# Self-attention scores in fp32 from four row tiles of TensorE, with the first pass's causal mask added on VectorE

**Profiler page.** How to read it: one execution, slowest core, us unless ns; L and a number is a source line. 1 busy time by engine, 2 the same in 40 slices (tenths; PEclk the granted TensorE clock), 3 DMA queues, 4 the chain that set the end, 5 groups by cost and what they waited for, 6 DMA issues and landing times. The chain is left out here.

```text
span 2187.9 us, 28819 instructions
## 1 busy us (share of the span) xinstructions
PE 1853.9 (85%) x8960; PEld 1074.6 (49%) x8960; DVE 1604.1 (73%) x4000; ACT 1071.5 (49%) x2744; POOL 625.0 (29%) x952
## 2 busy tenths in 40 slices
PE   6999999999997699999989989798897300699997
PEld 3354444544435366666744434575444100376675
DVE  3877868768743378888754888665888699699995
ACT  2466666667673265556623877342333300245443
POOL 5123232132110012112100450142323003367775
PEclk8899999999999799999989999899999555799999
DMA  8435154055010700000000000003001100000000
GB/s 187 86 58 89 30 85 84 9 98 85 2 59 20 228 2 1 1 1 1 1 1 0 0 0 0 20 0 94 1 18 30 25 0 21 16 15 15 15 16 20
DMA packets 57054, 78.53 MB, mean 36 GB/s; under 512 B 21332, under 2 KB 46283, under 8 KB 53195
## 3 DMA queue, kind: packets, MB, share of 16 engines
q1 hardware_dynamic: 52075, 73.83, 16.1%
q10 hardware_dynamic: 4832, 2.92, 0.5%
HBM read 49.28 MB, written 27.06 MB: 35 GB/s over the span
## 5 line engine op out<-in xcount | busy, mean ns | idle before, releaser
L554 DVE TENSOR_REDUCE nm<-banks 128x1 f32<-128x512 f32 (+3 forms) x608 | 368.8, 656 | 128.4 <-PE banks L750 103.3
L494 ACT ACTIVATE PT<-banks 128x512 f32<-128x512 f32 (+3 forms) x768 | 345.2, 493 | 189.6 <-PE banks L763 176.1
L1757 PE MATMUL banks<-XT,wguT 128*128 128x512 f32 x576 | 253.6, 603 | 8.5 <-ACT room L1749 5.0
L763 PE MATMUL banks<-Qs,XT 99*128 99x512 bf16 (+3 forms) x768 | 249.0, 331 | 10.4 <-ACT PT L494 10.1
L746 PE MATMUL banks<-XT,Qs 96*128 96x512 bf16 (+3 forms) x768 | 235.6, 338 | 20.3 <-DVE nm L554 11.0
L1208 ACT ACTIVATE Pr<-banks,nmx 128x77 f32<-128x77 f32 x512 | 159.0, 329 | 86.4 <-DVE nmx L1080 86.3
L426 POOL TENSOR_SCALAR_AFFINE_SELECT PT<-PT 128x512 f32<-128x512 f32 x128 | 81.3, 635 | 375.3 <-ACT PT L494 375.3
L1757 PEld LDWEIGHTS banks<-XT,wguT 128*128 128x128 f32 x576 | 111.3, 194 | 148.6 <-issue 133.3
L778 PE MATMUL banks<-PT,V 128*32 128x512 f32 (+3 forms) x1536 | 163.7, 498 | 0.0
L2609 PE MATMUL banks<-wguT,h_xqT 128*128 128x352 f32 x512 | 159.7, 465 | 0.1
L763 PEld LDWEIGHTS banks<-Qs,XT 99*128 99x128 bf16 x768 | 73.5, 98 | 172.9 <-ACT PT L494 121.8
(11 more groups left out here) (348 smaller groups left out, 3738.0 us busy)
## 6 DMA issues: line engine op xcount, KB each, us to landing
parts_d<-part SPq DMA_DIRECT2D x96, 128.0 KB, 2.4
Qs<-parts_d SPq DMA_DIRECT2D x96, 128.0 KB, 5.1
XT<-parts_d SPq DMA_DIRECT2D x16, 384.0 KB, 9.5
vw_d<-room SPq DMA_DIRECT2D x32, 154.0 KB
X<-in_x_dram SPq DMA_DIRECT2D x4, 1024.0 KB, 10.9
XT<-parts_d SPq DMA_DIRECT2D x16, 256.0 KB, 6.3
out_dram<-vt_xo SPq DMA_DIRECT2D x32, 128.0 KB, 1.7
D_d<-costs SPq DMA_DIRECT2D x4, 648.0 KB, 8.9
```

The costliest lines, as they stand in the source:

```text
L494: act.activation(PT[:, K % 3, h, 0:n], scores_at(G, k, h)[:, 0:n], ACT.Exp, scale=HD0 ** -0.5).then_inc(exp_done, 1)
L554: dve.tensor_reduce(out, a, AX.X, ALU.max, negate=True).then_inc(s_maxed, 1)
L763: mm = pe.matmul(o[:, 0:q1 - q0], Ks[0:ROWSM, G % NG, h, j * P:(j + 1) * P], Qs[0:ROWSM, G % NG, h, q0:q1], start=True, stop=True)
L1757: mm = pe.matmul(ps[:, m, :], env.wguT[:, c, k, m * P:(m + 1) * P], env.XT[:, c, BLK * b:BLK * b + BLK], start=c == 0, stop=c == CH - 1)
```

**Starting point.**

- time, median of 3 runs: 2192.45 us (2192.04 to 2196.69)
- profiled execution, its own time: 2189.65 us
- span of its profile: 2187.9 us
- TensorE (PE) busy: 1853.9 us, 85%
- VectorE (DVE) busy: 1604.1 us, 73%
- ScalarE (ACT) busy: 1071.5 us, 49%
- GpSimd (POOL) busy: 625.0 us, 29%
- TensorE clock granted, mean: 0.928 of full speed

**Task.**

```python
def _L0_attn_ref(x, in_proj_w, in_proj_b, out_proj_w, out_proj_b):
    qkv = x @ in_proj_w.T + in_proj_b
    q, k, v = jnp.split(qkv, 3, axis=-1)
    q = q.reshape(b, s, h, d)
    k = k.reshape(b, s, h, d)
    v = v.reshape(b, s, h, d)
    scores = jnp.einsum('bqhd,bkhd->bhqk', q, k) * d ** (-0.5)
    scores = jnp.where(_mask(s)[None, None], -jnp.inf, scores)
    attn = jax.nn.softmax(scores, axis=-1)
    ctx = jnp.einsum('bhqk,bkhd->bqhd', attn, v).reshape(b, s, e)
    return ctx @ out_proj_w.T + out_proj_b
...
x = _layernorm(x + _L0_attn_ref(x, L0_attn_in_proj_w, ...), axis=-1)
```

**Patch.**

- Queries and keys stay in fp32. The weights of the query and key projections are padded so that each head has 32 output rows (16 of the head, 16 zero; the bias gives one of the rows of the keys the value 1), so one projection makes four heads of one group of queries or of keys, and ScalarE writes it where the scores read it. The bf16 parts, the trip through DRAM and the stacking go away. There are 64 query and key projections in all instead of 32.
- A score matmul contracts over the 32 rows of its head, so the four heads of a group lie in four row tiles. Each step does two scores of heads 0 and 1 interleaved with two pieces of heads 2 and 3, then the product with V of the step before, then scores 2 and 3 with pieces 0 and 1, then the job.
- The first pass has one head per piece (768 in all instead of 608). On a chunk that holds the diagonal VectorE adds the mask and takes the minimum in one operation; on the others it keeps the reduction. The mask matmuls go away.
- The maxima are kept in fp32, in one row per head, instead of three bf16 rows.
- The first group's pieces begin after eight of the first jobs, and the rest of those jobs stand among the pieces.
- Keys and queries have two places each, by the batch's parity, and the loads of two weights of cross-attention move: `wkv` to after group 12, `wq` to after group 14.

```diff
-ROWS = 6 * HD0
-ROWSM = ROWS + 3
+HEAD_ROWS = 32
...
-PIECES = ([(0, (0, 1, 2, 3), 0, 128, 128), (1, (0, 1), 0, 256, 256), (1, (2, 3), 0, 256, 256)]
-          + [(t, (h,), 0, 128 * (t + 1), 512) for t in (2, 3) for h in range(GH)]
-          + [(t, (h,), 0, 512, 512) for t in range(4, TB) for h in range(GH)]
-          + [(4, (0, 1, 2, 3), 512, 640, 128), (5, (0, 1), 512, 768, 256), (5, (2, 3), 512, 768, 256)]
-          + [(t, (h,), 512, 128 * (t + 1), 512) for t in (6, 7) for h in range(GH)])
+KEY_CHUNKS = ([(t, 0, P * (t + 1)) for t in (3, 2, 1, 0)] + [(t, 512, P * (t + 1)) for t in (7, 6, 5, 4)] + [(t, 0, 512) for t in (4, 5, 6, 7)])
+FIRST_HEADS, LAST_HEADS = (2, 3), (0, 1)
+HEAD_ORDER = FIRST_HEADS + LAST_HEADS
...
-NP, NS, GROUPS = len(PIECES), len(PV_STEPS), B * NG
-RUN = 8
-AHEAD = 8
-
-
-def pieces_at(G, k):
-
-    g, at, spread = (G + 1, k + NS - RUN, NS) if k < RUN else (G + 2, k - RUN, NS)
-    if g == 1:
-        at, spread = k, RUN
-    if g >= GROUPS:
-        return []
-    first = AHEAD if g == 1 else 0
-    return [(g, i) for i in range(first + at * (NP - first) // spread, first + (at + 1) * (NP - first) // spread)]
+NKC, NS, GROUPS = len(KEY_CHUNKS), len(PV_STEPS), B * NG
+AHEAD = 4
+
+
+def chunk_at(G, k):
+
+    g, c = (G + 1, k + AHEAD) if k + AHEAD < NKC else (G + 2, k + AHEAD - NKC)
+    return (g, c) if g < GROUPS else None
...
-FIRST_JOBS = ([("x", 0, c, half) for half in range(2) for c in range(CH)] + [("qk", 0, n, half) for n in range(2) for half in range(2)]
-              + [("v", 0, i) for i in range(4)] + [("qk", 0, n, half) for n in (2, 3) for half in range(2)] + [("maxima", 0)])
+FIRST_JOBS = ([("x", 0, c, half) for half in range(2) for c in range(CH)] + [("qk", 0, f, 0, half) for half in range(2) for f in range(2)]
+              + [("v", 0, i) for i in range(4)] + [("qk", 0, f, g, half) for g in range(1, NG) for f in range(2) for half in range(2)]
+              + [("maxima", 0)])
+BEGUN = 8
...
-                    dve.tensor_copy(env.w_inT[:, c, 0:2 * D].rearrange("p (f d h) -> p f d h", f=8, d=HD0),
-                                    qk.rearrange("p (f h d) -> p f d h", f=8, h=GH)).then_inc(kept, 1)
-                    dve.tensor_copy(env.w_inT[:, c, 2 * D:3 * D], env.ps[:, c * 1024 + 2 * D:c * 1024 + 3 * D]).then_inc(kept, 1)
+                    dve.tensor_copy(env.w_qk[:, c, :, :].rearrange("p n (h r) -> p (n h) r", r=HEAD_ROWS)[:, :, 0:HD0],
+                                    qk.rearrange("p (n d) -> p n d", d=HD0)).then_inc(kept, 1)
+                    dve.tensor_copy(env.w_vT[:, c, :], env.ps[:, c * 1024 + 2 * D:c * 1024 + 3 * D]).then_inc(kept, 1)
...
-        Qs = sb("Qs", [P, NG, GH, S], BF16)
-        Ks = env.XT[:].rearrange("p c n -> p (c n)").bitcast(BF16).rearrange("p (g h n) -> p g h n", g=NG, h=GH)
+        Qs = sb("Qs", [P, 2, NG, S])
+        Ks = env.XT[:].rearrange("p c n -> p (c n)").rearrange("p (r g n) -> p r g n", r=2, g=NG)
...
-                def store_parts(b, n):
-
-                    sp.wait_ge(rest_split, 8 * b + 2 * n + 2)
-                    for half in range(2):
-                        for kind in range(3):
-                            g = 2 * (n // 2) + half
-                            sp.dma_start(parts_d[b:b + 1, g, n % 2, kind].rearrange("o d h n -> (o d h) n"),
-                                         part[kind][64 * half:64 * half + 64, n % 2, :]).then_inc(parts_out[n][half], 16)
-
-                def load_stack(b, g):
-
-                    for n in (2 * (g // 2), 2 * (g // 2) + 1):
-                        sp.wait_ge(parts_out[n][g % 2], 48 * (b + 1))
-                    if b > 0:
-                        sp.wait_ge(t_done, GH * NS * (NG * (b - 1) + g + 1))
-                    for qk_no, place, kind, n, times in HM_RUNS + L_RUNS:
-                        src = parts_d[b:b + 1, g, qk_no, kind:kind + n].rearrange("o k d h n -> (o k d) (h n)")
-                        for at in range(place, place + n * times, n):
-                            sp.dma_start((Qs, Ks)[qk_no][HD0 * at:HD0 * (at + n), g, :, :].rearrange("r h n -> r (h n)"), src).then_inc(stacked[g], 16)
-
-                store_parts(0, 0)
...
+                def place_maxima(G):
+
+                    sp.wait_ge(dve_kept, kept_by_dve(JOB_NO[("maxima", G)] + 1))
+                    for h in range(GH):
+                        lane = HEAD_ROWS * h + HD0
+                        sp.dma_start(Qs[lane:lane + 1, (G // NG) % 2, G % NG, :].rearrange("o (t q) -> o t q", q=P),
+                                     nmT[TB * h:TB * h + TB, :]).then_inc(nm_loaded, 16)
...
-                def split_rest(b, n, half):
-
-                    pool.wait_ge(dve_kept, kept_by_dve(JOB_NO[("qk", b, n, half)] + 1))
-                    cols = slice(512 * half, 512 * half + 512)
-                    step.then(pool.tensor_copy(part[1][:, n % 2, cols], rest[:, half, :]))
-                    pool.tensor_tensor(part[2][:, n % 2, cols], rest[:, half, :], part[1][:, n % 2, cols], ALU.subtract).then_inc(rest_split, 1)
...
-                def split_high(b, n, half):
-
-                    m = ORDER[n]
-                    act.wait_ge(job_done, JOB_NO[("qk", b, n, half)] + 1)
-                    if half == 0:
-                        for sent in range(2):
-                            if n >= 2:
-                                act.wait_ge(parts_out[n - 2][sent], 48 * (b + 1))
-                            elif b > 0:
-                                act.wait_ge(parts_out[n + 2][sent], 48 * b)
-                    act.activation(part[0][:, n % 2, 512 * half:512 * half + 512], banks[:, job_bank(("qk", b, n, half)), :],
-                                   ACT.Identity, bias=env.b_in[:, m:m + 1]).then_inc(high_split, 1)
+                def keep_qk(b, f, g, half):
+
+                    act.wait_ge(job_done, JOB_NO[("qk", b, f, g, half)] + 1)
+                    act.activation((Qs, Ks)[f][:, b % 2, g, 512 * half:512 * half + 512], banks[:, job_bank(("qk", b, f, g, half)), :],
+                                   ACT.Identity, bias=env.b_qk[:, NG * f + g:NG * f + g + 1]).then_inc(act_kept, 1)
...
-                def split_middle(b, n, half):
-
-                    m = ORDER[n]
-                    use = 8 * b + 2 * n + half
-                    dve.wait_ge(high_split, use + 1)
-                    if use >= 2:
-                        dve.wait_ge(rest_split, use - 1)
-                    dve.scalar_tensor_tensor(rest[:, half, :], banks[:, job_bank(("qk", b, n, half)), :], env.b_in[:, m:m + 1],
...
-                def maxima(G, i):
-
-                    t, heads, k0, k1, stride = PIECES[i]
-                    dve.wait_ge(s_done, NP * G + i + 1)
-                    if i == 0 and G > 0:
-                        dve.wait_ge(nm_split, G)
-                    out = nm[:, k0 // 512, heads[0]:heads[-1] + 1, t:t + 1]
-                    a = piece_at(G, i)
-                    if len(heads) > 1:
-                        a = a[:, 0:len(heads) * stride].rearrange("p (h k) -> p h k", k=stride)
+                def maxima(G, c):
+
+                    tile, k0, k1 = KEY_CHUNKS[c]
+                    for pos, h in enumerate(HEAD_ORDER):
+                        i = GH * (NKC * G + c) + pos
+                        dve.wait_ge(s_done, i + 1)
+                        if c == 0 and pos == 0 and G > 0:
+                            dve.wait_ge(nm_split, G)
+                        a, w, out = piece_at(i)[:, 0:k1 - k0], k1 - k0, nm[:, k0 // 512, h, tile:tile + 1]
+                        if k1 < P * (tile + 1):
+                            dve.tensor_reduce(out, a, AX.X, ALU.max, negate=True).then_inc(s_maxed, 1)
+                        else:
+                            dve.tensor_tensor_reduce(out=a, in0=a, in1=env.late[:, 512 - w:512], scale=-1.0, scalar=BIG, op0=ALU.add, op1=ALU.min,
+                                                     accum_out=out).then_inc(s_maxed, 1)
+
+                def split_maxima(G):
+
+                    dve.wait_ge(s_maxed, GH * NKC * (G + 1))
+                    if G > 0:
+                        dve.wait_ge(job_done, JOB_NO[("maxima", G - 1)] + 1)
                     else:
-                        out, a = nm[:, k0 // 512, heads[0], t:t + 1], a[:, 0:k1 - k0]
-                    dve.tensor_reduce(out, a, AX.X, ALU.max, negate=True).then_inc(s_maxed, 1)
-
-                def split_maxima(G):
-
-                    whole = nm[:, 0, :, :].rearrange("p h t -> p (h t)")
-                    dve.wait_ge(s_maxed, NP * (G + 1))
-                    step.then(dve.tensor_tensor(nm[:, 0, :, 4:TB], nm[:, 0, :, 4:TB], nm[:, 1, :, 4:TB], ALU.min))
-                    step.then(dve.tensor_copy(nmp[:, 0, :], whole))
-                    step.then(dve.tensor_tensor(whole, whole, nmp[:, 0, :], ALU.subtract))
-                    step.then(dve.tensor_copy(nmp[:, 1, :], whole))
-                    dve.tensor_tensor(nmp[:, 2, :], whole, nmp[:, 1, :], ALU.subtract).then_inc(nm_split, 1)
...
```

(179 more changed lines are left out.)

94 lines of the change are left out of this document (39 added, 55 removed).

**Effect.** The edit cost 10.1% of the run time.

The kernel after takes 2415.43 us (median of 4 runs, 2409.08 to 2419.23) against 2193.02 us, a ratio of 1.1008 with a 95% interval of 1.0981 to 1.1035: 222 us slower.

The account below looks back on a forecast made before the run. TensorE was taken to bound the kernel where the change acts. Sets of four (+57 us) and padded projections (+45) made +102, taken as +55 for overlap: 2247 us against 2193.02 before, range 2165 to 2310.

Parts of the forecast that it names:

- doubled projections: Query and key projections: weights padded to 32 rows per head double their 45.5 us, adding 45 us.
- +55: Whole kernel: the net growth in us taken from +102, because part of that overlaps with other work.
- A set of four row tiles costs what a set of four column tiles costs: Score and piece matmuls: 0.21 us per set beside its columns, 0.85 us at 384 columns, if row tiles act like column tiles.
- the sets of two per step: Loop: two sets per step take 1.71 us, 307 us over 180 steps, 57 more than some 250 for scores, pieces, masks.
- this +102: Whole kernel: growth in us from the sets of four and the padded projections, part of it overlapping with other work.
- VectorE loses its slack: Loop: with 768 maxima instead of 608 and a slower two-operand pass, VectorE has no slack left near 3 us per step.
- Starting without the trip through DRAM: Start: brings little; ScalarE waited 36.83 us for the first scores, but 16 projections now stand among the first pieces.
- The strongest way to the other side: Loop: the 0.21 us is drain hidden behind the next set; sets take 230 us, total about 2172 us; faster given 0.28.

**Why the prediction was right in direction and too small in size.**

The kernel got 222 us slower mainly because TensorE waits in its new order. The two passes have three PSUM banks each, and every set of four matmuls, two scores and two pieces of the first pass, ends in all its tiles together; so the last score and the last piece of the next set wait until ScalarE and VectorE have read the first banks of this one. With ScalarE and VectorE reading only 64 columns of every bank the kernel took 2345.5 us, 70 less than 2415.4, with all of TensorE's matmuls in place. Of the growth 150 us lie in 14 groups of the loop, 33 before them and 44 at the end of self-attention. In the 14 groups the time of the score matmuls, from the start of each matmul to the start of the next, grew from 287 us (17 of them idle) to 371; at the shortest time that sets of the same widths took they would need 288. So these 83 us are time over the shortest set: some 60 inside the sets, where a matmul waits for its bank, and some 20 behind them, before a product with V that waits for its operand. Of the 83, 47 went with the short reads; what the other 36 wait for was not tested. Second come the doubled projections: with the second half of every query and key projection left out the kernel took 2361.5 us, 54 less. With both cuts it took 2288.3, 127 less, so these two are separate terms. A lower clock at the end is the third: a run with filler matmuls there took 2386.2 us, 29 less.

The prediction had the direction, and its doubled projections were right. The step that failed is the wait of the bank rotation, which its sum put at nothing. That the rest of the sum, +55, is near what sets and projections cost TensorE in the 14 groups without the time over the shortest set (+1 and +50 us) is luck: one term was too large, and a discount that did not exist hid it.

- *The waits of the three-bank rotation, not in the sum.* This step failed: 70 us by the run with short reads, and some 60 us inside the sets of the 14 groups by the trace. One set of 512 columns took 1.57 us, because its last score and last piece waited for ScalarE and VectorE, and 1.17 with short reads. With the product with V moved behind both sets, so that nothing lay between them, the kernel took 2483.8 us, 68 more. The Trainium skill says in TensorEngine Tiling (Array Packing), PSUM Bottleneck, that emptying PSUM may become the limit once tiles make TensorE faster; here it limits TensorE without either reader being full (VectorE 335.9, ScalarE 290.9 of 550 us).
- *A set of four row tiles costs what a set of four column tiles costs, 0.21 us beside its columns, 0.85 us on average.* Nearly right. Where nothing waited, a set with 512 columns held TensorE for 1.07 us and one with 384 for 0.86, from its first matmul to the next operation; sets of the product with V took 1.00 and 0.78 by the same count. The weight loads for the product with V, which is tiled by columns, began only when such a set had ended, after 0.76 us without a load. The Trainium skill says in TensorEngine Tiling (Array Packing), Key Properties, that changing the tiling mode drains TensorE; the trace agrees with it in these 0.76 us.
- *So the sets of two per step, 307 us, cost 57 us more than the 250 us that scores, pieces and masks took.* Mis-sized: the 307 us is right, the 250 is not. It was left over after subtracting busy times of groups that overlap each other. From start to start those matmuls took 287 us in 168 steps, which makes 308 in the 180 steps of the sum, so this term should have been near nothing, or some 18 us for someone who takes the idle time of before off.
- *Weights padded to 32 rows per head double the projections; +45 us.* Right: 54 us by the run, 50 more in the 14 groups by the trace.
- *Part of this +102 overlaps with other work, so +55.* Wrong. The projections showed in full, and the two cuts gave 127 us together where singly they gave 70 and 54.
- *VectorE loses its slack at about 3 us per step.* Wrong, and without weight. VectorE was busy 335.9 of 550 us where it had been 403.2; with the add-and-minimum replaced by plain reductions the kernel took 2410.7 us, 5 less, with runs that overlap those of the kernel after. What counts is when VectorE gives a bank back, not how full it is.
- *Starting without the trip through DRAM brings little.* Not even that: the first exponential came at 100.9 us instead of 73.4. The doubled projections were the larger part of it; with half of each left out it came at 84.3.
- *The clock.* Missing. The granted clock fell to 0.50 where only scores and products with V were left, while it stayed at 1.00 there in the kernel before. With 64 unread score matmuls added it stayed at 1.00 and the kernel took 2386.2 us, 29 less.
- *Single jobs.* Missing. Transposes, V and output projections took 14 us more in the 14 groups, though their matmuls are the same in number; that they stand between sets in row tiles is the likely reason, not a tested one.
- *The strongest way to the other side, 2172 us, needed the 0.21 us to hide behind the next set.* It did not: a set in row tiles is followed by the product with V or, in most steps, by a job in another tiling, and the shortest sets still took 1.07 us.

**What to carry to other kernels.**

A busy share near 100% does not say that an engine never waits: TensorE counted as 97% busy in a loop of which 49 us of 676 went without any of its work, when its readers read less. Counting from the start of each matmul to the start of the next, and comparing with the shortest of the same shape, shows what the busy share hides. The same count gives a baseline that can be subtracted from; busy times of groups that overlap cannot. A discount for overlap needs an idle stretch that can be pointed at. When matmuls are made concurrent, look at who empties their banks: banks that fill together are emptied one after the other, and the rotation has to be deep enough for a whole set, or other work of TensorE has to lie between sets. (A deeper rotation was not run.) Padding an operand to fit a tile is paid by whatever produces it, here twice the projections.

**What the runs showed of the hardware that was not expected.**

- Four row tiles with fp32 operands run side by side nearly as well as four column tiles: 1.07 us for four matmuls of 512 columns in two passes each, against 1.00 us, both from the first matmul to the next operation.
- TensorE counted as busy 533.5 of 550 us in a loop whose sets of four took 83 us more in 14 groups than the shortest of their widths would have taken.
- TensorE's granted clock was 0.50 while TensorE counted as busy for 8.75 of 10 us, with scores in two of four row tiles at a time; with 64 more matmuls in the other two tiles, read by nobody, it stayed at 1.00 and the end of the stage was 23 us shorter.
- The add-and-minimum with an accumulator output is two instructions on VectorE: 715 ns for 512 columns and 141 ns to read the accumulator, against 686 ns for the plain reduction.
